# Counting the last node of the edges with ScalarE sign rows beside VectorE equality rows

**Profiler page.** How to read it: one execution, slowest core, us unless ns; L and a number is a source line. 1 busy time by engine, 2 the same in 40 slices (tenths; PEclk the granted TensorE clock), 3 DMA queues, 4 the chain that set the end, 5 groups by cost and what they waited for, 6 DMA issues and landing times.

```text
span 692.8 us, 10335 instructions
## 1 busy us (share of the span) xinstructions
PE 364.8 (53%) x3377; PEld 306.5 (44%) x3377; DVE 531.6 (77%) x1734; ACT 129.0 (19%) x244; POOL 427.5 (62%) x389
## 2 busy tenths in 40 slices
PE   0769946756156160795979159689698620000000
PEld 0743445756146160795776057659496520000000
DVE  4997887979999989995527899987975282563877
ACT  0111100242424333130203002020203030000312
POOL 1297300477878777777754777777768777367400
PEclk9995557568576675796989669797889855555555
DMA  9500000000000000000442212221202129731010
GB/s 258 140 1 0 0 1 0 3 2 2 1 2 1 1 3 1 2 3 2 90 118 38 36 11 30 31 33 20 41 10 42 10 27 206 89 93 39 7 38 24
DMA packets 49904, 25.31 MB, mean 37 GB/s; under 512 B 43454, under 2 KB 47503, under 8 KB 48699
## 3 DMA queue, kind: packets, MB, share of 16 engines
q1 hardware_dynamic: 36586, 21.80, 12.5%
q0 software_dynamic: 11520, 2.62, 6.3%
q10 hardware_dynamic: 1744, 0.25, 0.3%
HBM read 14.07 MB, written 10.42 MB: 35 GB/s over the span
## 4 chain that ended last, share of the span: by engine, by line
POOL 35%; issue 24%; DVE 21%; DMA 10%; DVEq 6%; PE 1%; SPq 1%; POOLq 1%; ACT 0%; ACTq 0%
POOL late L720 19%; POOL edge_list L782 14%; DMA spread_room<-ye_tab 3%; DMA edge_list<-ring_k,ring_i 2%; DVE oh L944 2%; DVE key L858 2%; DMA ring_k<-tabs 2%; DVE tabs L910 2%; POOL key L763 2%; DVEq L913 1%; DVE key L854 1%; DVE spread_room L1081 1%; DMA late<-in_edge_index 1%; DVEq L1254 1%; DVE tabs L1244 1%
## 5 line engine op out<-in xcount | busy, mean ns | idle before, releaser
L720 POOL DMA_INDIRECT late<-node_tab,srci x164 | 172.0, 1049 | 61.6 <-issue 61.6
L782 POOL DMA_INDIRECT edge_list<-ring_k,ring_i x144 | 157.9, 1096 | 45.3 <-issue 43.5
L467 PE MATMUL bank<-spread_room 128*65 128x64 bf16 x2048 | 129.3, 243 | 57.6 <-DVEq L461 57.6
L467 PEld LDWEIGHTS bank<-spread_room 128*65 128x65 bf16 x2048 | 128.2, 160 | 58.7 <-DVEq L461 58.7
L458 DVE TENSOR_SCALAR spread_room<-hcode 128x512 bf16<-128x512 bf16 x512 | 115.0, 304 | 26.9 <-PE bank L467 26.3
L562 PE MATMUL wide<-eye,u 128*128 128x128 f32 x112 | 23.8, 401 | 81.8 <-DVE u L705 76.4
L562 PEld LDWEIGHTS wide<-eye,u 128*128 128x128 f32 x112 | 21.4, 215 | 82.7 <-DVE u L705 70.7
L529 ACT ACTIVATE oh<-wide,b1c 128x512 f32<-128x512 f32 (+1 forms) x36 | 23.4, 652 | 173.6 <-PE wide L481 173.5
L782 POOL DMA_INDIRECT edge_list<-tabs x16 | 17.7, 1107 | 58.5 <-DVE tabs L994 53.9
L490 PEld LDWEIGHTS wide<-w,oh 128*128 128x128 f32 x264 | 33.9, 200 | 34.7 <-issue 20.7
L991 DVE SCALAR_TENSOR_TENSOR spread_room<-iota,late 128x128 bf16<-128x128 f32 x160 | 44.4, 346 | 0.0
(11 more groups left out here) (312 smaller groups left out, 674.9 us busy)
## 6 DMA issues: line engine op xcount, KB each, us to landing
spread_room<-ye_tab SPq DMA_DIRECT2D x4, 1056.0 KB, 11.8
ye_tab<-oh SPq DMA_DIRECT2D x64, 64.0 KB
late<-node_tab,srci POOLq DMA_INDIRECT x164, 2.4
spread_room<-in_x SPq DMA_DIRECT2D x4, 576.0 KB, 10.1
edge_list<-ring_k,ring_i POOLq DMA_INDIRECT x144
late<-in_edge_index SPq DMA_DIRECT2D x2, 1024.0 KB, 6.2
scan_tab<-late SPq DMA_DIRECT2D x1, 1536.0 KB, 6.0
edge_list<-spread_room SPq DMA_DIRECT2D x4, 264.5 KB, 4.2
```

The lines of the kernel that those rows point to most:

```text
L467: m = pe.matmul(bank7[0:DHI, 0:DLO], run[:, 0:DHI], run[:, DHI:DHI + DLO], start=(g == 0 and j == 0), stop=(g == H_GROUPS - 1 and j == HCO ...
L720: pool.indirect_dma_start(gath[:, l, :], None, node_tab, bass.IndirectOffsetOnAxis(ap=srci[:, l:l + 1], axis=0)).then_inc(signal, 16)
L782: pool.indirect_dma_start(edge_list, bass.IndirectOffsetOnAxis(ap=places, axis=0), keys, None, bounds_check=LIST_ROWS * ROW - 1, oob_is_er ...
```

**Timings so far.**

| what | value |
|---|---|
| time, median of 3 | 694.86 us (693.48 to 696.0) |
| the profiled execution: time, span | 694.68 us, 692.8 us |
| busy PE, DVE, ACT, POOL | 364.8, 531.6, 129.0, 427.5 us |
| share of the chain: POOL, issue, DVE, DMA | 35%, 24%, 21%, 10% |
| line 720, gathers on POOL, x164 | 172.0 us busy |
| line 458, equality rows on DVE, x512 | 115.0 us busy |
| line 467, count matmuls on PE, x2048 | 129.3 us busy |

**Computes.**

```python
M = Bc * Nc
src = jnp.concatenate([edge_index[0], loops])        # 262,144 edges and the self loops
dst = jnp.concatenate([edge_index[1], loops])        # both drawn from 0 to 16383
e = leaky_relu(a_src[src] + a_dst[dst])
e_max = segment_max(e, dst)
ee = exp(e - e_max[dst])
denom = segment_sum(ee, dst)
alpha = ee / (denom[dst] + 1e-16)
agg = segment_sum(h[src] * alpha, dst) + b_gat
scores = (_layernorm(agg) * ln_gamma + ln_beta).reshape(M, HEADS, NUM_EXPERTS).mean(1)
topk_s, topk_i = top_k(scores, 2)
w = softmax(topk_s)
for ei in range(NUM_EXPERTS):
    g = where(topk_i == ei, w, 0.0).sum(-1)
    out = out + g * (gelu(x @ W1[ei] + b1[ei]) @ W2[ei] + b2[ei])
```

**Patch.** Of the 2048 edge columns, VectorE keeps the first 768 in three groups as before and the last 332 in four pieces of 80 to 84. The 948 between are written by ScalarE: for each of 66 steps it stores the sign of (step - code) for both halves of the code, and TensorE multiplies 66 signs by 65 into a second PSUM region. Three pieces of 92 columns lie beside the weight preparation, the tower and its end; seven of 96 columns, each in two buffers by turns, lie one in each window of four expert tiles. At the end two small matmuls with a difference matrix turn the sum of sign products into counts and add them to the histogram. SyncE issues the first three expert loads and the histogram's round trip before the store of the first scan. The merge and the gates of a node part use fewer VectorE operations, and both parts end before the branch for further chunks.

```diff
+EARLY = 3
+THI, TLO = DHI + 1, DLO + 1
+STEPS = 2 * THI
+PIECE, TOWER_COLS = 96, 92
+ACT_FROM = EARLY * HCOL
+TOWER_PIECES, WINDOW_PIECES = 3, 7
+ROOM = 3 * PIECE * STEPS // 2
+DVE_FROM = ACT_FROM + TOWER_PIECES * TOWER_COLS + WINDOW_PIECES * PIECE
+DVE_PIECES = [84, 84, 84, 80]
...
+    step = np.zeros((THI, DHI), np.float32)
+    step[np.arange(DHI) + 1, np.arange(DHI)] = 0.5
+    step[np.arange(DHI), np.arange(DHI)] = -0.5
...
+        room_b = spread_room[:, :].bitcast(BF16)
+        tower_b = late[:, 0:3 * ECOL].bitcast(BF16)
...
-        TILES = [5, 8, 5, 5, 5, 5]
+        TILES = [5] + [4] * WINDOW_PIECES
+        SLOPES = [14, 13, 13, 13, 13]
...
+        def spread_codes(v, view, c0, n, lo, hi):
+
+            hl = view.rearrange("p b (a v) j -> p v a b j", a=2)
+            codes = hcode[:, :, c0:c0 + n].rearrange("p a (b j) -> p a b j", j=HRUN)
+            for d in range(lo, hi):
+                if d < DLO:
+                    v.tensor_scalar(hl[:, d], codes, d + 0.5, None, ALU.is_equal)
...
+        def count_side_dve(v, i):
+
+            v.wait_ge(h_used, EARLY + i)
+            c0, n, view = dve_piece(i)
+            spread_codes(v, view, c0, n, 0, DHI)
+            v.drain().then_inc(h_ok, 1)
+
+        def count_steps_act(act, i, lo, hi):
+
+
+            if lo == 0:
+                if 1 <= i < TOWER_PIECES:
+                    act.wait_ge(t_used, i)
+                elif TOWER_PIECES <= i < TOWER_PIECES + 2:
+                    act.wait_ge(h_used, EARLY)
+                elif i >= TOWER_PIECES + 2:
+                    act.wait_ge(t_used, i - 1)
+            c0, n, view = act_piece(i)
+            codes = hcode[:, :, c0:c0 + n].rearrange("p a (b j) -> p a b j", j=HRUN)
+            hl = view.rearrange("p b (a v) j -> p v a b j", a=2)
+            for d in range(lo, hi):
+                m = act.activation(hl[:, d], codes, ACT.Sign, bias=iota[:, d:d + 1], scale=-1.0)
+            if hi == THI:
+                m.then_inc(t_ok, 1)
...
+        def count_pe(pe, view, n):
+
+            for j in range(n):
+                run = view[:, j // HRUN, :, j % HRUN]
+                m = pe.matmul(bank7[0:DHI, 0:DLO], run[:, 0:DHI], run[:, DHI:DHI + DLO],
+                              start=False, stop=False, skip_group_check=True)
+            m.then_inc(h_used, 1)
...
+        def count_steps_pe(pe, i):
+            pe.wait_ge(t_ok, i + 1)
+            c0, n, view = act_piece(i)
+            for j in range(n):
+                run = view[:, j // HRUN, :, j % HRUN]
+                m = pe.matmul(bank7[0:THI, DLO:DLO + TLO], run[:, 0:THI], run[:, THI:THI + TLO],
+                              start=False, stop=False, skip_group_check=True)
+            m.then_inc(t_used, 1)
+
+        def steps_to_counts_pe(pe):
+
+            pe.wait_ge(step_in, 16)
+            pe.wait_ge(step_ev, 1)
+            pe.matmul(bank7[0:TLO, 256:256 + DHI], edge_sums[:, :], step[:, :], start=False, stop=True,
+                      skip_group_check=True).then_inc(step_mm, 1)
+            pe.wait_ge(step_ev, 2)
+            pe.matmul(bank7[0:DHI, 0:DLO], low_sums[:, :], step[0:TLO, 0:DLO], start=False, stop=True,
+                      skip_group_check=True).then_inc(step_mm, 1)
+
+        def steps_to_counts_act(act):
+
+            act.wait_ge(t_used, TOWER_PIECES + WINDOW_PIECES)
+            act.activation(edge_sums[:, :], bank7[0:THI, DLO:DLO + TLO], ACT.Copy).then_inc(step_ev, 1)
+            act.wait_ge(step_mm, 1)
+            act.activation(low_sums[:, :], bank7[0:TLO, 256:256 + DHI], ACT.Copy).then_inc(step_ev, 1)
+            act.wait_ge(step_mm, 2)
+            act.activation(hsum[:, :], bank7[0:DHI, 0:DLO], ACT.Copy).then_inc(hsum_ok, 1)
...
+                v.wait_ge(t_used, TOWER_PIECES)
...
         def chunk_merge(v, at, done):
 
-            hb, mc, old, new, dn = (n4[:, k, at] for k in range(5))
+            mc, cand, old, new, dn = (n4[:, k, at] for k in range(5))
             old_sum, new_sum, got = n16[:, 0, at], n16[:, 1, at], seg[:, at]
             top_, den, num = st[:, at, MX], st[:, at, DN], st[:, at, NM]
-            v.tensor_copy(hb, bc(has[:, at], HEADS))
-            v.drain()
-            v.tensor_scalar(mc, hb, -1.0, 1.0e30, ALU.add, ALU.mult)
-            v.drain()
-            v.tensor_tensor(mc, mc, got[:, :, MX], ALU.add)
-            v.drain()
-            v.tensor_tensor(mc, mc, top_, ALU.max)
+            v.tensor_tensor(cand, got[:, :, MX], absent[:, at], ALU.add)
+            v.drain()
+            v.tensor_tensor(mc, cand, top_, ALU.max)
             v.drain()
             v.tensor_tensor(old, top_, mc, ALU.subtract)
-            v.tensor_tensor(new, got[:, :, MX], mc, ALU.subtract)
-            v.drain()
-            v.tensor_scalar(new, new, 0.0, None, ALU.min)
+            v.tensor_tensor(new, cand, mc, ALU.subtract)
+            v.drain()
+            v.tensor_scalar(new, new, -1.0e4, None, ALU.max)
+            v.drain().then_inc(a_req, 1)
...
+            v.scalar_tensor_tensor(cen, bc(mean, HE), -1.0 / HE, cen, ALU.mult, ALU.add)
+            v.drain()
+            v.tensor_tensor(x2, cen, cen, ALU.mult)
             v.drain()
             v.reduce_sum(var, x2, axis=X)
-            v.drain()
-            v.tensor_scalar(var, var, 1.0 / HE, EPS, ALU.mult, ALU.add).then_inc(fin_var[i], 1)
+            v.drain().then_inc(fin_var[i], 1)
...
-            for e in range(EXPERTS):
-                for o in range(EXPERTS):
-                    if o != e:
-                        v.tensor_tensor(n4[:, 3 + e, at, o], sc[:, :, o], sc[:, :, e],
-                                        ALU.is_ge if o < e else ALU.is_gt)
-                    else:
-                        v.memset(n4[:, 3 + e, at, o], 0.0)
...
+            for k in range(1, EXPERTS):
+                n_k, step = EXPERTS - k, EXPERTS + 1
+                early_, late_ = sc[:, :, 0:n_k], sc[:, :, k:EXPERTS]
+                v.tensor_tensor(x2[:, :, EXPERTS * k:EXPERTS * k + step * (n_k - 1) + 1:step], early_, late_, ALU.is_ge)
+                v.tensor_tensor(x2[:, :, k:k + step * (n_k - 1) + 1:step], late_, early_, ALU.is_gt)
+            v.drain()
+            v.reduce_sum(loss, x2.rearrange("p s (e o) -> p s e o", o=EXPERTS), axis=X)
+            v.drain()
             v.wait_ge(fin_exp[i], 1)
-            v.tensor_tensor(ex, ex, sel, ALU.mult)
+            v.scalar_tensor_tensor(ex, loss, 1.5, ex, ALU.is_lt, ALU.mult)
...
+            ye_rows = ye_tab.rearrange("e (p s) h -> p e s h", s=SLOTS)
+            sp.wait_ge(ye_st, stored_by(9 * (EXPERTS - 1)))
+            sp.wait_ge(h_used, EARLY + len(DVE_PIECES))
+            sp.wait_ge(t_used, TOWER_PIECES + WINDOW_PIECES)
+            for e in range(EXPERTS - 1):
+                sp.dma_start(ye[:, e], ye_rows[:, e]).then_inc(ye_in[0], 16)
+
+            sp.wait_ge(hsum_ok, 1)
+            sp.dma_start(last_tab[0:NODES].rearrange("(a b) -> a b", b=DLO), hsum[:, :]).then_inc(hsum_st, 16)
+            sp.wait_ge(hsum_st, 32)
+            sp.dma_start(lastc[:, :], last_tab.rearrange("(p s) -> p s", s=SLOTS)).then_inc(hsum_in, 16)
...
             sp.wait_ge(scan_ok, 1)
             sp.dma_start(first_rows, scans[:, 0:LEAST_COLS, :]).then_inc(first_st, 16)
...
+                if n == 6:
+                    act.wait_ge(codes_ok, 1)
+                    count_steps_act(act, 0, 0, THI)
...
+                if r <= LAYERS:
+                    count_steps_act(act, 1, sum(SLOPES[:r]), sum(SLOPES[:r + 1]))
...
+            count_steps_act(act, 2, 0, THI)
+            for k in range(TILES[0]):
                 expert_act(act, k)
-
+            for w in range(WINDOW_PIECES):
+                n = TILES[w + 1]
+                for q in range(n):
+                    k += 1
+                    expert_act(act, k)
+                    count_steps_act(act, TOWER_PIECES + w, THI * q // n, THI * (q + 1) // n)
+            steps_to_counts_act(act)
             act.wait_ge(a_req, 1)
             exp_edges(act, 0, LEAST_COLS)
...
             count_last_pe(pe, 1)
             pe.wait_ge(nt_ok, 1)
-            k = 0
-            for g, tiles in zip(range(EARLY - 1, H_GROUPS), TILES):
-                for _ in range(tiles):
+            count_steps_pe(pe, 2)
+            for k in range(TILES[0]):
+                expert_tile(pe, k)
+            count_last_pe(pe, EARLY - 1)
+            for w in range(WINDOW_PIECES):
+                for _ in range(TILES[w + 1]):
+                    k += 1
                     expert_tile(pe, k)
-                    k += 1
-                count_last_pe(pe, g)
-                if g == EARLY:
+                count_steps_pe(pe, TOWER_PIECES + w)
+                if 1 <= w <= len(DVE_PIECES):
+                    count_side_pe(pe, w - 1)
+                if w == 1:
                     pe.wait_ge(upper_ok, 1)
                     pe.transpose(bank6[0:1, 0:P], ecnt[:, 6:7], eye[:, :]).then_inc(upper_mm, 1)
+            steps_to_counts_pe(pe)
+            k += 1
```

(193 more changed lines are left out.)

4 lines of the change are left out of this document (removed).

**Effect.** Run time went up by 5.7%.

The changed kernel took 734.74 us (median of 5 runs, 733.35 to 740.47) against 694.86 us before: ratio 1.0571, 95% interval 1.0532 to 1.0609. The profiled execution, at 740.47 us, is the longest of the five.

The account below looks back on a forecast made before the run. It took GpSimd's gathers to bind up to the first scan before, and ScalarE's seven windows, waiting on TensorE, to delay the exponentials after the change: 604 + 57 + 46.5 = 707.5 us; forecast 707, range 688 to 731.

Parts of the forecast that it names:

- work taken off VectorE buys nothing by itself: Up to the first score scan: GpSimd's gathers bind, VectorE waits 19.75 us, so less counting there buys almost nothing.
- The serial windows: Seven windows: nothing overlaps a window's end; ScalarE waits while TensorE counts, about 77 us of waits beside 155 of work.
- the Sign operation: In each window, 66 Sign operations of 192 elements on ScalarE, estimated 0.27 us apart, 17.8 us.
- The sum to the exponentials: First window near 369, 155 us work, about 77 us waits, 3 us differences: exponentials start near 604, 49 us late.
- The gains behind the exponentials: Exponentials to upper merge: 81 us cut to about 57; the 56.5 us after it lose some 10.
- The other side of the forecast: Sign operations near 0.15 us apart end windows by 545, gathers still bind, shorter tail: about 663 us; faster 0.19.

**Why the prediction had the sign right and the size wrong.**

The forecast was 707 us, slower, with a range to 731; measured were 734.74 us. The main cause of the loss is that the seven windows of expert tiles and sign rows became one serial chain over ScalarE and TensorE, and the first scan's exponentials stand behind it in ScalarE's program order. They started at 634.73 us instead of 555.38, and VectorE waited 77.83 us for them with its data long there. Leaving the windows' sign rows and their counts out brought the kernel to 682.62 us, and keeping all of them but placing the next window's first two tiles ahead of the counts on TensorE brought it to 684.77, both against 697.25 us for the kernel before on that chip and 737.1, by the ratio, for the changed one.

- **That work taken off VectorE buys nothing by itself** held. Its equality rows went from 115.0 to 74.1 us, and it still waited 19.64 us for the first gathers, 19.75 before. The last gather was issued at 596.14 us against 594.55, so a less busy VectorE did not speed GpSimd up either.
- **The serial windows** held. Seven times ScalarE stood still, 6.4 to 12.8 us each, until TensorE had counted, as foreseen from the order of the two programs.
- **The term that was mis-sized is the Sign operation.** The forecast put the starts of Sign operations 0.27 us apart; they were 0.345 us apart. 7 x 66 x 0.075 makes 34.7 us. The tiles' own operations overlapped too and took 23.6 us instead of the 30 of the forecast, so the windows' work was 28 us over it, as much as the whole miss. With 51 of 66 steps in five windows, which brings their work to about what 0.27 us would make, the kernel took 710.86 us, 26.2 less than the 737.1 of the changed one, for 25.9 us of operations left out.
- **The rows of before held the right number.** Operations of 64 elements followed each other 0.244 us apart, and the groups of the biased Gelu have 687 ns for 512 elements and 368 ns for 128, which is 0.83 ns an element. 0.244 + 128 x 0.00083 = 0.350 us. The 0.27 us is what comes out if some 0.09 us of overlap are taken off a row of 160 elements and 0.337 us, scaled to 192 (0.364 us). That row's operation has no bias tensor, and the Sign has one. What this costs stands in the runs too: the change gave the square root of the tower a bias tensor (`eps`, with a constant scale), and at the same 33 elements its mean went from 232 to 324 ns. 0.364 + 0.092 = 0.456 us, and the Sign took 0.453. The Gelu and the square root before, then the square root after:

```profile
L529 ACT ACTIVATE oh<-wide,b1c 128x128 f32<-128x128 f32 x4 | 1.5, 368 | 0.4 <-PE wide L481 0.3
...
L555 ACT ACTIVATE s<-s 128x33 f32<-128x33 f32 x7 | 1.6, 232 | 4.9 <-DVE s L700 4.9
```

```profile
L671 ACT ACTIVATE s<-s,eps 128x33 f32<-128x33 f32 x7 | 2.3, 324 | 3.3 <-DVEq L815 3.0
```

- The Trainium skill's page "ScalarE: Activation LUTs" (section "What ACT_TABLE_LOAD costs") gives 280 ns + 0.833 ns an element for an operation whose bias is a pointer, and an overlap of some 93 ns back to back: for 192 elements an estimate of 440 ns each, 347 ns apart. The trace agrees to 3%, with a mean of 453 ns and 345 ns apart.
- **The sum to the exponentials**, forecast and measured: first tile of the first window at 369 and 375.3; work in the windows 155 and 183.0 us; waits 77 and 73.3 us, the last count among them; differences 3 and 3.1 us. The measured ones add up to 634.7. The 6 us of the first term belong in part to the profiled execution, the longest: in the kernels without the windows' sign rows, with two tiles ahead and with fewer steps, the same up to there, that tile came at 367.7, 367.8 and 372.9.
- **The gains behind the exponentials** were of the right size: 55.2 us to the upper merge (forecast 57) and 48.4 us from there (forecast 46.5, before 56.5). The shorter gates and merges gave back these 8 us in those three kernels too.
- **The other side of the forecast was too good.** It had 663 us if ScalarE were quick enough, bound by the gathers. With the windows' sign rows and counts left out the kernel stood at 682.62 us: behind the last gather GpSimd paused 9.86 us and fetched the node ends of the upper part in 26.6 us, and VectorE waited 17.28 us for these.

What was not tried: the three sign pieces beside the weight preparation and the tower by themselves. They stayed in all kernels, and the two without the window chain were still faster than before, so they cost less than the rest gains.

**What to carry to other kernels.**

Before moving work to an idle engine, write down its queue and that of the engine it alternates with, one under the other. Where each waits for the other's last step, their times add up, as the work and the waits of the windows did here; putting the consumer's next input ahead of the long job in the producer's queue was worth 52 us here without one operation less. Price a small ScalarE operation by its start-to-start time at its own size and with its own operands, and count how many there are: a VectorE group of 256 columns took 14.76 us before, 58 ns a column, and 66 Sign operations for 96 columns take 66 x 0.345 us, 237 ns a column.

**What the runs showed of the hardware that was not expected.**

ScalarE's groups in the changed kernel (busy us, mean ns of one, idle before):

```profile
L534 ACT ACTIVATE spread_room<-hcode,iota 128x192 bf16<-128x192 bf16 x462 | 162.5, 453 | 0.0
L534 ACT ACTIVATE late<-hcode,iota 128x184 bf16<-128x184 bf16 x198 | 67.8, 439 | 0.1
L645 ACT ACTIVATE oh<-wide,b1c 128x512 f32<-128x512 f32 (+1 forms) x36 | 23.1, 645 | 92.2 <-PE wide L597 92.2
```

Sign rows, Gelu and copies alternated within the windows without a table load between them: ScalarE loaded a table at 338.54 and not again until 633.44.

TensorE was busy for 18 to 23 us in each stretch of 35 to 39 us between 401 and 626 us, a window and its counts, and was granted 0.59 to 0.68 of its clock there, against 0.87 from 420 to 460 us and 0.82 from 460 to 500 us before, where it was busy for 34 and 30 us. It runs at one of two levels, 1.2 or 2.4 GHz, and its timeline in the changed kernel shows what that did to the two kinds of matmul:

```profile
401.77 6.21 PE L565 MATMUL bank<-spread_room 128*66 128x65 bf16 x96 [10.21 <-ACT spread_room L534]
...
410.38 1.10 PE L606 MATMUL wide<-w,oh 128*128 128x64 f32 x8
...
416.01 1.97 PE L606 MATMUL wide<-w,oh 128*128 128x64 f32 x8 [3.47 <-ACT oh L645]
```

Eight f32 matmuls of a tile took 1.10 us at a granted clock of 1.00 (408 to 412.5 us) and 1.97 us at 0.50 (416 to 418 us), after further idle time. The bf16 count matmuls hardly felt it. The 96 at 435.22, after 10.53 us of idle time, took 6.28 us at a granted 0.54 (435.5 to 441.3 us), 65 ns each, and the 84 right behind them 5.42 us at 1.00, again 65 ns each. What holds them at this pace no run here shows.
